# Scores as row tiles, a shorter quantisation of x, and a last matmul in six steps

## The diff under test

The keys are loaded once as 128 x 256, without zeros. Each batch's score matmul contracts only its own 32 rows, with the four batches one after another for each half q, and the halves of the first two batches go to separate places in PSUM. The first two batches' maxima are taken by halves. For x, the floor 1e-8 is applied to the unnormalised values as a floor that POOL computes from the variance; the constant stays in `xm`, is transposed in f32 and is taken off when ACT reads PSUM. A guard of the second quantisation goes to POOL. The down matmul writes both halves of the columns at once.

```diff
-        keys = sb("keys", [P, B, S])
+        keys = sb("keys", [P, S])
+        SCORES = [[S_BANK[b][:, q * S:(q + 1) * S] for q in range(ST)] for b in range(B)]
+        SCORES[0][1], SCORES[1][1] = bank[6][:, 0:S], bank[4][:, 0:S]
-        DN_PS = [bank[0][:, 0:P], bank[4][:, 0:P]]
+        DN_PS = bank[0][:, 0:D]
...
-            sp.wait_ge(keys_zeroed, 1)
-            for b in range(B):
-                rows = slice(b * R, (b + 1) * R)
-                sp.dma_start(keys[rows, b, :], ctx_own[rows, :]).then_inc(keys_in, 16)
+            sp.dma_start(keys[:], ctx_own).then_inc(keys_in, 16)
...
-            nc.gpsimd.memset(keys[:], 0.0).then_inc(keys_zeroed, 1)
-            pool.wait_ge(cst_in, 16)
-            nc.gpsimd.tensor_copy(ident_b[:], ident).then_inc(consts_ready, 1)
+            pool.wait_ge(var_ready, NORMS)
+            link(nc.gpsimd.tensor_scalar(veps4[:, 0:1], mv[:, 4, 1:2], LN_EPS, QEPS * QEPS, ALU.add, ALU.mult))
+            nc.gpsimd.tensor_tensor(floor4[:], veps4[:, 0:1], half[:, 1:2], ALU.pow).then_inc(floor4_ready, 1)
             inverse_deviation()
...
+            pool.wait_ge(half_top, 1)
+            nc.gpsimd.tensor_scalar(sh[:, 2:3], sh[:, 0:1], 1.0 / QMAX, QEPS, ALU.mult, ALU.max).then_inc(half_guarded, 1)
...
+            def half_maximum(b, q):
+                dve.wait_ge(s_done, 1 if (b, q) == (0, 0) else ST)
+                nc.vector.tensor_reduce(nmx[:, b, q:q + 1], SCORES[b][q], AX.X, ALU.max, negate=True).then_inc(max_ready, 1)
...
-            maximum(0)
-            maximum(1)
+            for b in range(2):
+                for q in range(ST):
+                    half_maximum(b, q)
+            maximum(2)
             inverse_sums(0)
-            maximum(2)
             inverse_sums(1)
             maximum(3)
             inverse_sums(2)
...
-            nc.vector.tensor_scalar(xn[:], PV_PS, mv[:, 4, 0:1], 1.0 / QMAX, ALU.subtract, ALU.mult).then_inc(xn4_ready, 1)
+            nc.vector.tensor_scalar(xn[:], PV_PS, mv[:, 4, 0:1], None, ALU.subtract).then_inc(xn4_ready, 1)
             dve.wait_ge(xn4_ready, 1)
             link(nc.vector.tensor_reduce(sx[:, 0:1], xn[:], AX.X, ALU.max, apply_absolute_value=True))
+            dve.wait_ge(floor4_ready, 1)
+            link(nc.vector.tensor_scalar(sx[:, 3:4], sx[:, 0:1], 1.0 / QMAX, floor4[:], ALU.mult, ALU.max))
+            link(nc.vector.reciprocal(sx[:, 2:3], sx[:, 3:4]))
+            nc.vector.tensor_scalar(xm[:], xn[:], sx[:, 2:3], MAGIC, ALU.mult, ALU.add).then_inc(xm_ready, 1)
+
             dve.wait_ge(rstd_ready, NORMS)
-            nc.vector.tensor_scalar(sx[:, 3:4], rstd[:, 4:5], QMAX, None, ALU.mult).then_inc(vstep, 1)
-            n[0] += 1
-            link(nc.vector.tensor_scalar(sx[:, 1:2], sx[:, 0:1], rstd[:, 4:5], QEPS, ALU.mult, ALU.max))
-            link(nc.vector.reciprocal(sx[:, 2:3], sx[:, 1:2]))
-            link(nc.vector.tensor_scalar(xm[:], xn[:], sx[:, 3:4], sx[:, 2:3], ALU.mult, ALU.mult))
-            nc.vector.tensor_scalar(xq[:], xm[:], MAGIC, -MAGIC, ALU.add, ALU.add).then_inc(xq_ready, 1)
+            link(nc.vector.tensor_scalar(sx[:, 1:2], sx[:, 3:4], rstd[:, 4:5], None, ALU.mult))
...
-            nc.scalar.copy(xqt[:], bf16_blocks(XQT_PS, KD)).then_inc(xq_copied, 1)
+            nc.scalar.activation(xqt[:], XQT_PS[:, 0:D].rearrange("p (c q) -> p c q", c=KD), ACT.Copy,
+                                 bias=-MAGIC).then_inc(xq_copied, 1)
...
-            for b in range(B):
-                if b >= 2:
-                    pe.wait_ge(wq_copied, b - 1)
-                for q in range(ST):
-                    last = mm(S_BANK[b][:, q * S:(q + 1) * S], xn[:, q * P:(q + 1) * P], keys[:, b, :], start=True, stop=True)
-                last.then_inc(s_done, 1)
+            for q in range(ST):
+                pe.wait_ge(wq_copied, 2 * q + 2)
+                for b in range(B):
+                    rows = slice(b * R, (b + 1) * R)
+                    last = mm(SCORES[b][q], xn[rows, q * P:(q + 1) * P], keys[rows, :], start=True, stop=True)
+                    if (b, q) == (0, 0):
+                        last.then_inc(s_done, 1)
+            last.then_inc(s_done, 1)
...
             pe.wait_ge(wq_copied, EARLY_TURNS)
+            pe.wait_ge(exp_done, 2 * ST)
             pe.wait_ge(x3_copied, 1)
...
-                last = nc.tensor.transpose(bf16_blocks(XQT_PS, KD)[:, c, :], xq[:, c * P:(c + 1) * P], ident_b[:])
+                last = nc.tensor.transpose(XQT_PS[:, c * P:(c + 1) * P], xm[:, c * P:(c + 1) * P], ident)
...
-            for n in range(KD):
-                for c in range(C4):
-                    rows = min(P, I4 - c * P)
-                    last = mm(DN_PS[n], hqt[0:rows, c, :], w2q[0:rows, c, n * P:(n + 1) * P], start=c == 0, stop=c == C4 - 1)
-                last.then_inc(dn_done, 1)
+            for c in range(C4):
+                rows = min(P, I4 - c * P)
+                last = mm(DN_PS, hqt[0:rows, c, :], w2q[0:rows, c, :], start=c == 0, stop=c == C4 - 1)
+            last.then_inc(dn_done, 1)
```

More of the change, by code:

```diff
@@ L113, in program @@
         fold = cst[:, C_FOLD:C_DEC]
-        ident_b = sb("ident_b", [P, P], BF16)
-        half = sb("half", [P, 1])
+        half = sb("half", [P, 2])
         zeros_b = sb("zeros_b", [P, 512], BF16)
@@ L195, in program @@
         xm = sb("xm", [P, D])
-        xq = sb("xq", [P, D], BF16)
+        veps4 = sb("veps4", [P, 1])
+        floor4 = sb("floor4", [P, 1])
         xqt = sb("xqt", [P, KD, P], BF16)
@@ L214, in program @@
         keys_in = sem("keys_in")
-        keys_zeroed = sem("keys_zeroed")
         keys_scaled = sem("keys_scaled")
@@ L288, in program @@
         pv_done = sem("pv_done")
-        xq_ready = sem("xq_ready")
+        floor4_ready = sem("floor4_ready")
+        half_guarded = sem("half_guarded")
+        xm_ready = sem("xm_ready")
         xq_turned = sem("xq_turned")
@@ L297, in program @@
         h4_ready = sem("h4_ready")
+        half_top = sem("half_top")
         hm_ready = sem("hm_ready")
@@ L320, in program @@
         GATE4, UP4 = [bank[1], bank[3]], [bank[2], bank[7]]
-        DN_PS = [bank[0][:, 0:P], bank[4][:, 0:P]]
+        DN_PS = bank[0][:, 0:D]
         HPART = 4
-        def bf16_blocks(b, n):
-            return b[:, 0:n * P // 2].bitcast(BF16).rearrange("p (c q) -> p c q", c=n)
         PIECES = [(w1n, slice(r, min(r + 3, R1)), range(r, min(r + 3, R1))) for r in range(0, R1, 3)]
@@ L425, in inverse_deviation @@
                 link(nc.gpsimd.tensor_scalar(veps[:, k:k + 1], mv[:, k, 1:2], GN_EPS if k == 1 else LN_EPS, 1.0, ALU.add, ALU.mult))
-                nc.gpsimd.tensor_tensor(rstd[:, k:k + 1], veps[:, k:k + 1], half[:], ALU.pow).then_inc(rstd_ready, 1)
+                nc.gpsimd.tensor_tensor(rstd[:, k:k + 1], veps[:, k:k + 1], half[:, 0:1], ALU.pow).then_inc(rstd_ready, 1)
             def low_weights(k):
@@ L434, in low_weights @@
                                         up_hi[:, k % WBUFS, 0:w].bitcast(F32), ALU.subtract).then_inc(w_lo, 1)
-            link(nc.gpsimd.memset(half[:], -0.5))
+            nc.gpsimd.memset(half[:, 1:2], 0.5)
+            link(nc.gpsimd.memset(half[:, 0:1], -0.5))
             nc.gpsimd.memset(table[:], 0.0).then_inc(consts_ready, 1)
@@ L606, in _ @@
             norm(3, ACC).then_inc(xn3_ready, 1)
+            def half_maximum(b, q):
+                dve.wait_ge(s_done, 1 if (b, q) == (0, 0) else ST)
+                nc.vector.tensor_reduce(nmx[:, b, q:q + 1], SCORES[b][q], AX.X, ALU.max, negate=True).then_inc(max_ready, 1)
             def maximum(b):
-                dve.wait_ge(s_done, b + 1)
                 nc.vector.tensor_reduce(nmx[:, b, :], S_BANK[b][:].rearrange("p (q l) -> p q l", q=ST), AX.X, ALU.max,
-                                        negate=True).then_inc(max_ready, 1)
+                                        negate=True).then_inc(max_ready, ST)
             def inverse_sums(b):
@@ L668, in _ @@
             dve.wait_ge(h4_ready, 1)
[L669 to L676, removed]
+            nc.vector.tensor_reduce(sh[:, 0:1], h4[:, 0:HALF4], AX.X, ALU.max, apply_absolute_value=True).then_inc(half_top, 1)
             dve.wait_ge(vstep, n[0])
+            link(nc.vector.tensor_reduce(sh[:, 1:2], h4[:, HALF4:], AX.X, ALU.max, apply_absolute_value=True))
+            dve.wait_ge(half_guarded, 1)
             link(nc.vector.scalar_tensor_tensor(out=sh[:, 3:4], in0=sh[:, 1:2], scalar=1.0 / QMAX, in1=sh[:, 2:3],
@@ L688, in _ @@
                 cols = slice(c * P, (c + 1) * P)
-                dve.wait_ge(dn_done, c + 1)
-                nc.vector.scalar_tensor_tensor(out=o4[:, cols], in0=DN_PS[c], scalar=sh[:, 3:4],
+                dve.wait_ge(dn_done, 1)
+                nc.vector.scalar_tensor_tensor(out=o4[:, cols], in0=DN_PS[:, cols], scalar=sh[:, 3:4],
                                                in1=sw_b[:, 2 * I4 + c * P:2 * I4 + (c + 1) * P],
@@ L776, in _ @@
                         scale_weights(i)
-            act.wait_ge(keys_in, 16 * B)
```

(10 more changed lines are left out.)

## What the kernel has to compute

```python
# L1_xattn: q, k, v are (4, 256, 256); 8 heads of 32 rows, so each core owns one head of each batch
qk = jnp.einsum('bhdq,bhdl->bhql', qh, kh) * scale       # contraction over 32 rows
sm = jax.nn.softmax(qk, axis=-1)
ret = jnp.einsum('bhql,bhdl->bhdq', sm, vh)

# L1_ffn: x is quantised by row, weights by row, h by row
def _quant_dequant(v, axis):
    scale = jnp.max(jnp.abs(v), axis=axis, keepdims=True) / QMAX      # 127
    scale = jnp.maximum(scale, EPS)                                   # 1e-8
    q = jnp.clip(jnp.round(v / scale), -QMAX, QMAX)
    return q * scale
gate_up = jnp.einsum('bsh,oh->bso', xq, w1q)
h = jax.nn.silu(gate) * up
return jnp.einsum('bsi,oi->bso', hq, w2q)
```

## Where the time went without the edit

| | |
|---|---|
| time, median of 3 runs | 90.45 us (89.93 to 91.98) |
| profiled execution: its own time | 90.53 us |
| profiled execution: span of its slowest core | 88.6 us (others 84.7 to 88.4) |
| PE busy | 78.0 us (88%), 465 instructions |
| PE weight loads | 58.2 us (66%) |
| ACT busy | 48.0 us (54%) |
| DVE busy | 44.2 us (50%) |
| POOL busy | 41.5 us (47%) |
| chain that ended last, by engine | PE 59%, POOL 13%, DMA 8%, DVE 7% |
| mean granted clock of the slowest core, share of full | 0.953 |

### One profiled run, no edit

One profiled execution on the slowest core, in us unless ns is written; L12 is line 12 of the kernel. 1 busy time (PEld: TensorE's weight loads), 2 busy tenths in 40 slices (PEclk: granted clock), 3 DMA queues, 4 the chain that ended last, 5 costly groups with the idle time before them and its releaser, 6 DMA issues.

```text
span 88.6 us, 1387 instructions; the slowest of 8 cores (84.7 to 88.6 us)
## 1 busy us (share of the span) xinstructions
PE 78.0 (88%) x465; PEld 58.2 (66%) x465; DVE 44.2 (50%) x118; ACT 48.0 (54%) x103; POOL 41.5 (47%) x50
## 2 busy tenths in 40 slices
PE   4961699999799979999999999978999999999850
PEld 1530639973548947999999997656988558454430
DVE  1410002155363884824369976863437838369650
ACT  6011021839401929946458539999839988332200
POOL 6310000099999907999999994000303803003020
PEclk9999555999999999999999999999999999999996
DMA  1999999999999999999998200000720000000001
GB/s 49 113 255 320 334 299 311 319 327 305 328 333 313 320 367 342 334 301 351 327 295 284 84 0 0 0 0 10 292 93 0 0 0 0 0 0 0 0 0 59
DMA packets 5552, 15.65 MB, mean 177 GB/s; under 512 B 669, under 2 KB 1578, under 8 KB 5418
## 3 DMA queue, kind: packets, MB, share of 16 engines
q1 hardware_dynamic: 5546, 15.57, 55.7%
HBM read 15.43 MB, written 0.14 MB: 176 GB/s over the span
## 4 chain that ended last, share of the span: by engine, by line
PE 59%; POOL 13%; DMA 8%; DVE 7%; issue 6%; SPq 2%; ACT 1%; DVEq 0%; POOLq 0%
PE bank L924 13%; PE bank L949 11%; POOL up_lo L433 10%; DMA arena<-wh_dram 8%; PE bank L857 7%; PE bank L956 4%; PE bank L996 4%; PE bank L826 4%; PE bank L939 3%; PE bank L1003 3%; DVE arena L661 2%; PE bank L868 2%; PE bank L1012 2%; PE bank L1067 1%; POOL rstd L426 1%
## 5 line engine op out<-in xcount | busy, mean ns | idle before, releaser
L433 POOL TENSOR_TENSOR up_lo<-up_raw,up_hi 128x704 fp32r<-128x704 f32 (+1 forms) x18 | 29.9, 1699 | 14.9 <-ACT up_hi L704 14.9
L826 PE MATMUL bank<-zeros_b 128*128 128x512 bf16 x55 | 14.7, 406 | 1.2 <-DVE zeros_b L500 1.2
L949 PE MATMUL bank<-down_w,hid_t 128*128 128x256 f32 x50 | 13.7, 386 | 0.3 <-DVE hid_t L571 0.3
L704 ACT CAST up_hi<-up_raw 128x704 fp32r<-128x704 f32 (+1 forms) x18 | 13.7, 777 | 0.0
L924 PE MATMUL bank<-up_hi,xt_hi 128*128 128x352 f32 (+1 forms) x36 | 11.0, 387 | 0.1
L771 ACT ACTIVATE sg<-bank,rstd 128x176 f32<-128x176 f32 x18 | 7.2, 406 | 6.9 <-PE bank L924 5.3
L826 PEld LDWEIGHTS bank<-zeros_b 128*128 128x128 bf16 x55 | 5.5, 102 | 6.5 <-DVE zeros_b L500 1.2
L949 PEld LDWEIGHTS bank<-down_w,hid_t 128*128 128x128 f32 x50 | 8.3, 190 | 1.6 <-DVE hid_t L571 1.0
L571 DVE COPY hid_t<-bank 128x128 f32<-128x128 f32 (+1 forms) x18 | 6.1, 337 | 6.6 <-PE bank L939 6.5
L924 PE MATMUL bank<-up_hi,xt_lo 128*128 128x352 f32 (+1 forms) x36 | 8.8, 324 | 0.0
L924 PE MATMUL bank<-up_lo,xt_hi 128*128 128x352 f32 (+1 forms) x36 | 8.7, 323 | 0.0
(11 more groups left out here) (150 smaller groups left out, 116.6 us busy)
## 6 DMA issues: line engine op xcount, KB each, us to landing
up_raw<-moe_up_dram SPq DMA_DIRECT2D x17, 352.0 KB, 11.5
down_w<-moe_down_dram SPq DMA_DIRECT2D x5, 640.0 KB, 15.8
w1n<-w_dram SPq DMA_DIRECT2D x1, 1408.0 KB, 14.6
arena<-ctx_t_dram SPq DMA_DIRECT2D x2, 512.0 KB, 7.4
sw_b<-sw_dram SPq DMA_DIRECT2D x1, 832.0 KB, 4.6
w2n<-w_dram SPq DMA_DIRECT2D x1, 704.0 KB, 16.8
up_raw<-moe_first_dram SPq DMA_DIRECT2D x1, 368.0 KB, 9.0
arena<-wg_dram SPq DMA_DIRECT2D x1, 256.0 KB, 7.9
```

Of the source, the lines that this page charges most:

```text
L433: nc.gpsimd.tensor_tensor(up_lo[:, k % WBUFS, 0:w], up_raw[:, k % RAWS, 0:w], up_hi[:, k % WBUFS, 0:w].bitcast(F32), ALU.subtract).then_in ...
L704: nc.scalar.copy(up_hi[:, k % WBUFS, 0:w], up_raw[:, k % RAWS, 0:w]).then_inc(w_hi, 1)
L826: mm(bank[b][:], zeros_b[:, 0:P], zeros_b[:], start=True, stop=True)
L949: last = mm(ACC, hid_t[:, e % HTS, o:o + P], down_w[:, j, :], start=False, stop=j == CH - 1)
```

## Measured

The kernel now needs 1.3% more time.

The changed kernel took 91.61 us in the median (91.36 to 97.18), the kernel before 90.19 us (89.58 to 91.98), four executions each. The ratio is 1.0134, with a 95% interval of 1.0073 to 1.0194: slower by a little over one per cent. Single times of one kernel scatter by more than the effect: the kernel before ran 42 times more, with a median of 90.90 us, and the changed kernel, ten times in all, had a median of 91.6 us. By these plain medians the loss is 0.7 us. The cores also differ by 1.5 to 5.5 us within one execution.

What follows compares the result with a forecast made beforehand. PE and the chain DVE, ACT, POOL were taken to share the bound in the last 25 us. Softmax plus 0.4, transposes plus 0.1, last matmul and guard minus 0.1 each: plus 0.3 us, 90.7 us, range 89.5 to 92.1 us.

Steps and rivals of the forecast that it cites:

- The sum: Whole kernel: all priced terms together add 0.3 us, giving 90.7 us; within 2% had a chance of 0.82.
- The softmax: Behind the scores: three half maxima wait for all scores, so POOL starts scaling near 68.2 instead of 67.82 us, plus 0.4 us.
- The quantisation of x: Before the transposes: losing a DVE pass saves nothing, as warming matmuls held PE until 77.09 us; f32 transposes add about 0.1 us.
- The last matmul: At the end: 1.16 us shrinks by perhaps 0.45 us, but both scaling halves follow it, leaving a gain of 0.1 us.
- The guard on POOL: Second quantisation: moving its guard to POOL saves 0.1 us.
- The fall of the clock: Behind the short scores: PE idles about 2 us, its clock halves, giving 92.5 us; slower by over 2% had chance 0.13.

Runs made afterwards that it cites:

- the scores part alone: The kernel before with only compact keys, row tiles, maxima by halves, the third batch's maximum before the first inversion, and the wait for first exponentials: 91.45 us, ratio 1.0163.
- the rest alone: The changed kernel with wide, cleared keys, full-height scores and whole maxima in the old order put back: 91.09 us against 90.92 us for before, ratio 1.0019.

## Afterwards

### Why the prediction was right in the time and wrong in three of its steps

The kernel lost 1.3% by the ratio and 0.64 us in the mean of the eight cores' spans. The main cause, as the spans and traces of all cores show it, is that the shorter scores leave PE idle and its clock falls. The scores part shortened the scores on PE from 3.45 to 1.08 us, but POOL, which DVE and ACT feed, began to scale the probabilities 4.35 us after the last norm instead of 4.30 us. PE then stood idle for 2.1 us, and on six of eight cores of the changed kernel's first profile its granted clock fell from 1.00 to 0.50 (2.4 to 1.2 GHz). From the scaling of the last norm to the output store, called the tail here, these cores need 23.63 to 23.70 us, the other two 23.19 and 23.21 us, and all cores before 22.93 or 22.94 us. With warming matmuls in the gap no clock fell there, and all eight needed 23.19 or 23.20 us. So in the tail a fall costs 0.5 us, and the rest of the loss, on every core, is 0.25 us.

The parts alone say the same. With the scores part alone the kernel took 91.45 us against 90.92 us for the kernel before (ratio 1.0163), the mean span was 0.60 us longer (87.93 against 87.33 us), and the clock fell on six of eight cores. With the rest alone it took 91.09 us (ratio 1.0019), the mean span was 0.14 us longer, no clock fell, and the tail was 0.21 us longer: a small loss that the time can't resolve.

One thing stays open. Filling the gap gave back 0.5 us in the mean span of the cores (87.97 to 87.46 us, 87.33 us before), but the time, which is the slowest core's, kept a ratio of 1.0134 (91.35 us against 90.92 us). Which core is slowest depends on when its last norm starts, which scatters by some 4 us between the cores of one execution. In the mean, the span of the slowest core was 88.97 us before, 89.52 us with the change and 89.46 us with the gap filled, with standard errors of 0.11, 0.24 and 0.17 us. The last two can't be told apart. How much of the slowest core's loss is the clock, and how much the scatter of that start, isn't shown.

Point by point:

- **The sum.** Plus 0.3 us was forecast, with no fall of the clock, and 90.7 us. The tails without a fall show plus 0.25 us. That the two are so close is luck: the softmax was priced 0.35 us too high, the last matmul 0.23 us and the guard 0.06 us too low, and these errors nearly cancel. The measured 91.61 us lies in the range of 89.5 to 92.1 us, and within 2% was the likeliest outcome named. The forecast left out the clock's part, which came; what else lies between 90.7 and 91.61 us isn't told apart from scatter.
- **The softmax, priced at plus 0.4 us: the term was mis-sized.** It measured plus 0.04 to 0.05 us. The forecast had the scores done 2.7 us after the start of the norm (66.2 us against 63.52 us), going by column tiles that took 1.57 us, and three half maxima waiting for that. The row tiles took 1.08 us and were done 2.4 us after the norm. The first half maximum began 2.0 us after the norm and the four ran in one piece of 1.57 us, so the wait was gone.
- **The quantisation of x, priced at nothing saved and 0.1 us for transposes in f32: right.** The warming matmuls still held PE for 2.16 us up to the transposes, and those took 0.22 us instead of 0.11 us.
- **The last matmul, priced as a gain of 0.1 us: wrong sign.** It cost 0.13 us, shown by putting the twelve steps back alone, in the kernel with the gap filled (tails 23.06 us in the median instead of 23.19 us). The matmul shrank by 0.23 us, not by 0.45 us (1.16 to 0.93 us); the second scaling behind it added 0.26 us; and the last sum on DVE took 0.39 us instead of 0.29 us, because POOL's sum now ran at the same time. The Trainium skill, in "SBUF — State Buffer", section "Who interferes with whom", states that a DVE instruction with two SBUF inputs contends with a GpSimd instruction that reads SBUF, and calls the ports they share an exclusive lock. The traces agree on the contention, 0.39 us in the overlap and 0.29 us without one. How long DVE was held isn't shown: POOL's recorded span ends at 87.17 us and DVE's sum at 87.32 us, less than 0.29 us later, but POOL's spans are rough.
- **The guard on POOL, priced as a gain of 0.1 us:** the direction was right, the gain was 0.04 us, from the distance between the gate matmul and the scaling of h (4.60 us before, 4.56 us after).
- **The fall of the clock, left out of the sum and named as the strongest way to the other side: it came.** Its price was put at 92.5 us, with the values, transposes and warming matmuls at half clock. It cost 0.5 us in the tail, not nearly 2 us, because the clock was low for some 3.4 us only. For part of that stretch the transposes wait for POOL even at full clock, so the slower PE cost little there, and the clock was back before the ten warming matmuls, which took 2.16 us as before. The value matmuls took 1.57 to 1.60 us in the changed kernel's first profile, whether the clock had fallen or not; on four cores of other profiles, where it came back latest, they took 1.65 to 1.78 us. What failed here was the length of the slow stretch, and that the fall was treated as the exception: of the 32 cores in four profiles with row tiles and no warming, 25 lost the clock.

### What to carry to other kernels

Before an engine's work is shortened, look at what the engine behind it waits for: 2.4 us less of scores on PE started POOL's part of the softmax no earlier and left a hole of 2.1 us in PE's queue. Look at the order there too: DVE took a maximum of 0.68 us before it inverted sums that were ready. Where such a hole opens in a kernel that keeps PE at full clock with filler matmuls, fill it: that gave back 0.5 us in the mean of the cores' spans, though the slowest core's time didn't show it here. Every core's clock has to be looked at, since the slowest core of the profile can be one that kept it. A matmul cut in two halves may be slower as a matmul and faster as a stage, when the first half's result is read while the second is made: here the last matmul took 1.16 instead of 0.93 us in two halves, and the end came 0.13 us earlier.

### What the runs showed of the hardware

The f32 score matmuls of 32 contracted rows, four side by side, overlap well: eight calls took 1.08 us, where eight calls over 128 rows took 3.45 us and eight column-tiled value calls of the same 256 columns 1.57 us. The Trainium skill describes such overlap in "TensorE: Matmul & The Clock Gate", section "The mechanism"; the traces agree, with a factor of 3.2.

The granted clock doesn't fall in every hole of the same length: the idle time behind the scores was 2.11 us on a core that kept 1.00 and 2.10 us on one whose clock fell, and there the fall came 1.2 us after work had returned. In both, PE was busy up to the hole.
